# Local attention: the queries' rotation sum on GpSimd, keys and queries normalised in two operations on VectorE

## The edit

The add of the sine and cosine products is split. Its query half goes to GpSimd, behind the inverse norm of the same tile and with a new semaphore `q_sum`; its key half stays on VectorE at the old place. The norm multiplication is split too: the keys' half stays at the old place in the step, and the queries' half comes after the weighting and the output addition, just ahead of the squared norms. TensorE waits for the keys' half (`krot_ready`) before it turns the keys, and for the queries' half (`rot_ready`) before it turns the queries.

```diff
@@ -265,6 +265,8 @@
         q_rot = sem("q_rot")
         k_rot = sem("k_rot")
         rot_sum = sem("rot_sum")
+        q_sum = sem("q_sum")
+        krot_ready = sem("krot_ready")
         mx_ready = sem("mx_ready")
         rs_ready = sem("rs_ready")
         hT_ps = sem("hT_ps")
@@ -541,6 +543,8 @@
                     if m:
                         pool.wait_ge(rot_ready, m)
                     inverse_norm(b_rn[:], b_ss[:]).then_inc(b_rn_ready, 1)
+                    pool.wait_ge(q_rot, 2 * m + 2)
+                    G.tensor_tensor(b_ra[:, 0:INNER], b_ra[:, 0:INNER], b_rb[:, 0:INNER], ALU.add).then_inc(q_sum, 1)
                     pool.drain()
 
                 def b_step(k):
@@ -1112,8 +1116,8 @@
 
                 def b_sine(i, a):
                     m, at = l * STEPS_B + i, l * UPS + i % UPS
-                    if a and m:
-                        dve.wait_ge(rot_sum, m)
+                    if m:
+                        dve.wait_ge(rot_sum if a else q_sum, m)
                     here = slice(a * INNER, (a + 1) * INNER)
                     swapped = qk_home(l, i, a).rearrange(halves, h=HEADS, b=2)[:, :, ::-1, :]
                     mult(b_rb[:, here].rearrange(halves, h=HEADS, b=2), swapped,
@@ -1129,18 +1133,22 @@
 
                 def b_rotated(i):
                     m = l * STEPS_B + i
-                    dve.wait_ge(q_rot, 2 * m + 2)
                     dve.wait_ge(k_rot, 2 * m + 2)
-                    V.tensor_tensor(b_ra[:], b_ra[:], b_rb[:], ALU.add).then_inc(rot_sum, 1)
-
-                def b_normalised(i):
+                    V.tensor_tensor(b_ra[:, INNER:], b_ra[:, INNER:], b_rb[:, INNER:], ALU.add).then_inc(rot_sum, 1)
+
+                def b_normalised(i, a):
                     m = l * STEPS_B + i
-                    dve.wait_ge(rot_sum, m + 1)
-                    dve.wait_ge(b_rn_ready, m + 1)
-                    if m:
-                        dve.wait_ge(qT_ps, m)
-                    mult(b_qk_rot[:].rearrange(heads, d=DIM), b_ra[:].rearrange(heads, d=DIM),
-                         b_rn[:].unsqueeze(2).broadcast_to([P, 2 * HEADS, DIM])).then_inc(rot_ready, 1)
+                    here = slice(a * INNER, (a + 1) * INNER)
+                    if a:
+                        dve.wait_ge(rot_sum, m + 1)
+                        dve.wait_ge(b_rn_ready, m + 1)
+                        if m:
+                            dve.wait_ge(qT_ps, m)
+                    else:
+                        dve.wait_ge(q_sum, m + 1)
+                    mult(b_qk_rot[:, here].rearrange(heads, d=DIM), b_ra[:, here].rearrange(heads, d=DIM),
+                         b_rn[:, a * HEADS:(a + 1) * HEADS].unsqueeze(2).broadcast_to([P, HEADS, DIM])
+                         ).then_inc(krot_ready if a else rot_ready, 1)
 
                 def b_maximum(i):
                     m = l * STEPS_B + i
@@ -1181,11 +1189,13 @@
                     if 0 <= k - 3 < TILES:
                         b_sums_inverted(k - 3)
                     if 0 <= k - 1 < TILES:
-                        b_normalised(k - 1)
+                        b_normalised(k - 1, 1)
                     if 0 <= k - 3 < TILES:
                         b_weighted(k - 3)
                     if 0 <= k - 4 < TILES:
                         b_added(k - 4)
+                    if 0 <= k - 1 < TILES:
+                        b_normalised(k - 1, 0)
                     if k < TILES:
                         b_squared_norms(k)
                         b_sine(k, 1)
@@ -1276,7 +1286,8 @@
                     a_projected(last - 1)
                     b_rotated(0)
                     a_outputs(last)
-                    b_normalised(0)
+                    b_normalised(0, 1)
+                    b_normalised(0, 0)
                     b_squared_norms(1)
                     b_sine(1, 1)
                     b_sine(1, 0)
@@ -1549,13 +1561,14 @@
 
                 def b_turned(i):
                     m = l * STEPS_B + i
-                    pe.wait_ge(rot_ready, m + 1)
+                    pe.wait_ge(krot_ready, m + 1)
                     if i:
 
                         pe.wait_ge(p_exp, 2 * m)
                     elif l:
                         pe.wait_ge(xc_ready, (l + 1) * STEPS_C)
                     b_turn(i, 1, wide[2][:, 0:512]).then_inc(kT_ps, 1)
+                    pe.wait_ge(rot_ready, m + 1)
                     b_turn(i, 0, wide[2][:, 512:1024]).then_inc(qT_ps, 1)
 
                 def b_masks(u):
```

## The computation

```python
q = l2norm(q) * qs
k = l2norm(k) * ksc
q, k = rotary_xpos(q, k)          # q*cos*scale + rotate_half(q)*sin*scale; k likewise, with /scale
o = local_attention(q, k, v)      # windows of 64, scores, softmax, weighted values
x = x + o.transpose(0, 2, 1, 3).reshape(b, n, INNER) @ wo
```

## The kernel as it stood

| | before |
|---|---|
| time, median of 3 | 524.53 us (524.46 to 525.29) |
| the profiled execution: time, span | 525.19 us, 523.4 us |
| granted TensorE clock, mean | 0.991 |
| TensorE matmul busy | 481.6 us (92%) |
| VectorE busy | 443.0 us (85%) |
| ScalarE busy | 334.6 us (64%) |
| GpSimd busy | 252.3 us (48%) |
| stage B, layer 0 and layer 1 (starts of the score maxima) | 174.2 to about 301 us, then to 472.7 us |

### Its profile

One profiled execution on the slowest core, in us unless ns is written; L12 is line 12 of the kernel. 1 busy time (PEld: TensorE's weight loads), 2 busy tenths in 40 slices (PEclk: granted clock), 3 DMA queues, 4 the chain that ended last, 5 costly groups with the idle time before them and its releaser, 6 DMA issues.

```text
span 523.4 us, 13813 instructions
## 1 busy us (share of the span) xinstructions
PE 481.6 (92%) x5324; PEld 355.6 (68%) x5324; DVE 443.0 (85%) x935; ACT 334.6 (64%) x775; POOL 252.3 (48%) x232
## 2 busy tenths in 40 slices
PE   7679998999998789899999999988999999999993
PEld 3356665656655557677777789856787777778992
DVE  6757779787889999999999867699999999995775
ACT  3436555545454568687888774458788888876352
POOL 4586886696615534343434333243342433422376
PEclk9989999999999999999999999999999999999997
DMA  6400000000000101121212202001121311211002
GB/s 175 135 1 3 2 1 2 2 1 3 2 1 1 43 22 43 26 47 27 48 27 46 47 10 83 1 20 43 23 46 25 94 43 29 48 36 22 4 11 71
DMA packets 21837, 17.19 MB, mean 33 GB/s; under 512 B 9698, under 2 KB 17292, under 8 KB 21772
## 3 DMA queue, kind: packets, MB, share of 16 engines
q1 hardware_dynamic: 21772, 16.31, 12.7%
HBM read 5.69 MB, written 1.05 MB: 13 GB/s over the span
## 4 chain that ended last, share of the span: by engine, by line
PE 44%; POOLq 20%; DVE 14%; issue 12%; POOL 5%; ACT 3%; DVEq 1%; DMA 1%; SPq 0%; ACTq 0%
POOLq L481 17%; PE wide L1521 7%; PE wide L1667 5%; PE bank L1632 4%; PE wide L1547 4%; PE wide L1611 4%; PE wide L1580 4%; PE bank L1521 3%; DVE b_ra L1134 2%; PE bank L1622 2%; DVE b_qk_rot L876 2%; PE wide L1598 2%; PE bank L1598 2%; PE wide L1677 2%; ACT b_p L755 2%
## 5 line engine op out<-in xcount | busy, mean ns | idle before, releaser
L480 POOL TENSOR_TENSOR b_rn<-b_ss,power 128x16 f32<-128x16 f32 x32 | 93.4, 2919 | 154.4 <-DVE b_ss L1127 154.4
L755 ACT ACTIVATE b_p<-wide,b_mx 128x128 f32<-128x128 f32 x256 | 69.5, 382 | 44.7 <-DVE b_mx L1150 44.7
L480 POOL TENSOR_TENSOR a_rn<-a_ss,power 128x64 f32<-128x64 f32 x7 | 74.4, 10636 | 22.5 <-DVE a_ss L944 22.5
L1521 PE MATMUL wide<-b_wqkv,hT 128*128 128x512 f32 x126 | 66.4, 616 | 3.8 <-DVE b_ra L876 2.9
L1385 PE MATMUL wide<-a_f 64*128 64x128 f32 x768 | 52.8, 285 | 7.2 <-issue 5.1
L1385 PEld LDWEIGHTS wide<-a_f 64*128 64x128 f32 x768 | 46.9, 192 | 18.1 <-issue 16.8
L624 ACT ACTIVATE a_S<-wide 128x512 f32<-128x512 f32 x32 | 19.1, 597 | 49.5 <-PE wide L1385 49.5
L1547 PEld LDWEIGHTS wide<-ident,b_qk_rot 128*128 128x128 f32 x256 | 29.1, 141 | 25.6 <-DVE b_qk_rot L876 15.8
L1667 PE MATMUL wide<-c_hT,c_w 128*128 128x256 f32 x192 | 46.4, 379 | 0.0
L1150 DVE TENSOR_REDUCE b_mx<-wide 128x8 f32<-128x1024 f32 x32 | 39.0, 1219 | 5.4 <-PE wide L1580 4.2
L1127 DVE TENSOR_REDUCE b_ss<-b_sq 128x16 f32<-128x1024 f32 x32 | 39.0, 1219 | 5.2 <-ACT b_sq L731 2.4
(11 more groups left out here) (167 smaller groups left out, 1106.6 us busy)
## 6 DMA issues: line engine op xcount, KB each, us to landing
b_vb<-b_v SPq DMA_DIRECT2D x64, 130.0 KB, 2.4
b_wqkv<-L_ffn_wqkv SPq DMA_DIRECT2D x2, 768.0 KB, 5.2
result<-xn SPq DMA_DIRECT2D x8, 128.0 KB, 1.8
xs<-xs SPq DMA_DIRECT2D x32, 31.8 KB
c_w<-L_ffn_w SPq DMA_DIRECT2D x4, 170.5 KB
x<-L_attn_x SPq DMA_DIRECT2D x1, 512.0 KB, 5.3
b_wo<-L_ffn_wo SPq DMA_DIRECT2D x2, 256.0 KB, 6.1
x<-L_attn_x SPq DMA_DIRECT2D x2, 128.0 KB, 2.4
```

What stands on the lines that cost most here:

```text
L480: G.tensor_tensor(out, x, power[:, 0:1].broadcast_to(list(out.shape)), ALU.pow)
L755: last = nc.scalar.activation(b_p[:, h], wide[2][:, h * KEYS:(h + 1) * KEYS], ACT.Exp, bias=b_mx[:, h:h + 1], scale=-1.0)
L1521: return T.matmul(out, hT[:, i // UPS % 2, at:at + P], b_wqkv[:, a * INNER:(a + 1) * INNER], start=True, stop=True)
```

## On the chip

Slower: a run takes 1.6% more time than it did.

The kernel takes 533.55 us (533.09 to 534.02, 4 runs) against 524.71 us before (4 runs): ratio 1.0164, 95% interval 1.0152 to 1.0176. It is slower by 8.8 us.

What follows compares the result with a forecast made beforehand. The prediction took TensorE, VectorE and a loop through ScalarE to bound stage B together at about 8.25 us a step, leaving only the edges: 524.5 + 0.9 - 1.1 = 524.3 us, range 521.8 to 526.4.

Steps and rivals of the forecast that it cites:

- TensorE, VectorE and a loop through ScalarE meet at 8.25 us a step, so relief of VectorE gives nothing.: Steady part of stage B: three cycles meet at about 8.25 us; VectorE's saved 0.5 us becomes a wait for the squares.
- loop through ScalarE: Stage B, one step: score maximum, exponentials, squares, squared norms, sines, cosines, next maximum; about 8.25 us.
- The faster way: Layers' edges: VectorE, not the loop, sets some 14 steps, 14 x 0.5 us, giving 517.5 us; chance of faster 0.32.
- Half of a 1215 ns add leaves VectorE, 0.5 us a step are left over.: Each stage B step: VectorE loses about 0.6 us of add, pays about 0.1 us for the split multiplication.
- The way to a slower time: GpSimd's 1.5 us add stretches VectorE operations 0.1 us beyond their 0.5 us over 32 steps: 528.6 us; chance of slower 0.27.
- GpSimd's add takes 1.5 us and is done a microsecond before it is wanted.: Each step: 512 columns take twice the 728 ns of 256, ending about 1 us before the late query multiplication.
- The edges: First tile of layer 0 costs 0.9 us; start of layer 1 and both layers' tails give back 1.1 us.
- The tails: Ends of both layers: shorter VectorE work gives back about 0.3 us each.
- the start of layer 1: Beginning of layer 1: shorter VectorE work gives back about 0.5 us.

## Afterwards

### Why the prediction was wrong

The prediction was 524.3 us, within 521.8 to 526.4 us, with no change beyond 0.2% as the likeliest case (0.41). Measured were 533.55 us against 524.71 us, a ratio of 1.0164 (1.0152 to 1.0176).

**The main cause.** GpSimd's add of the queries' half starts 0.06 to 0.08 us ahead of VectorE's add of the keys' half in most steps. In one of them it is, from the start of the squared norms, 4.59 us to the one (266.73 to 271.32, through the inverse norm) and 4.65 us to the other (to 271.38, through sines, cosines and score maximum). Both read two tensors in SBUF, and VectorE's add waits for the other: it takes 1.75 us instead of 0.68 us for 512 columns, in 24 of 32 tiles. VectorE becomes the limit of the step, which goes from 8.25 to 8.45 us. Four measurements show it. With the sum back on VectorE and the rest of the change kept, the kernel took 526.43 us and a step 8.26 us. With nothing changed in the kernel before but an add of two spare tensors on GpSimd at that place, it took 547.7 us, VectorE's add of 1024 columns 2.29 instead of 1.22 us, and a step 8.91 us. With a fill on GpSimd at that place, as long as the add but reading nothing, it took 525.23 us, and VectorE's add kept its 1.22 us. And with the whole change kept but the weighting, which reads PSUM, put beside GpSimd's add in place of the key add, it took 527.11 us and a step 8.26 us.

**"TensorE, VectorE and a loop through ScalarE meet at 8.25 us a step, so relief of VectorE gives nothing."** That relief gives nothing held. With the weighting first, VectorE did get its relief, it waited 0.31 us a step for ScalarE's squares, and the step stayed at 8.26 us. But the three don't meet at one length. In the kernel before, the maxima on VectorE came every 8.02 us between 228 and 252 us, with 0.10 us of waiting for the squares in each step, so the loop through ScalarE closes in 8.02 us. TensorE's score matmuls came every 8.25 to 8.30 us, from 217 us on. VectorE was using up a lead, and from about 252 us on it followed TensorE's 8.25 us. That TensorE shows no gap doesn't tell this: it is shown busy for 8.44 of 8.44 us in a step of the changed kernel too, where VectorE is the limit. The faster way, in which VectorE sets 14 steps at the layers' edges, didn't happen either: with the weighting first the first steps of layer 0 took 8.54, 9.89 and 8.53 us, against 8.54, 9.88 and 8.54 us before.

**"Half of a 1215 ns add leaves VectorE, 0.5 us a step are left over."** This is the step that failed, and its sign was wrong. The operation was costed by its size alone, 0.6 us. Beside GpSimd's add it took 1.75 us. VectorE's work in a full step is 8.45 us without a gap; take off the 1.07 us of waiting and it is 7.38 us, 0.87 us under the 8.25 us. So 0.87 us of each 1.07 us were hidden, and 0.20 us were seen in each step that had taken 8.25 us. Where VectorE's steps had taken 8.02 us (228 to 252 us) they grew by up to 0.43 us. In the two profiles, 7.9 us apart, the first maximum comes 0.37 us later, the rest of layer 0 takes 3.39 us more (129.33 against 125.94 us from the first maximum to the last) and layer 1 4.12 us more (125.93 against 121.81 us).

**The way to a slower time.** The prediction gave a slower time a chance of 0.27 and named this mechanism for it, GpSimd's reading and writing stretching the VectorE operations beside it. It allowed for a stretch of 0.6 us a step, 0.1 us more than the 0.5 us that VectorE was to have in hand, and put the time at 528.6 us. Both sizes were too small, and their errors went against each other: the stretch was 1.07 us and the room 0.87 us, so that 0.20 us a step came out. The prediction took no number from a row for the stretch. One was in the trace of the kernel before. The timeline of the first tile there has a two-column add on GpSimd that starts 0.06 us behind the start of VectorE's multiplication of 1024 columns (168.35 us, 1.23 us long):

```profile
168.41 1.22 POOL L474 TENSOR_TENSOR st<-st,power 128x2 f32<-128x2 f32 x1 [0.16 <-issue]
```

and the same operation has this mean in stage C (groups of the kernel before, 205 to 340 us), where it mostly has no such neighbour:

```profile
L474 POOL TENSOR_TENSOR c_st<-c_st,power 128x2 f32<-128x2 f32 x8 | 1.6, 195 | 14.5 <-DVE c_st L1202 14.5
```

Two columns took 1.22 us and ended at 169.63 us, 0.05 us behind VectorE's operation. In that row GpSimd came second and waited for the whole of VectorE's operation; in the changed kernel VectorE comes second. Had the prediction taken the same wait for VectorE, it would have had 1.2 us a step instead of 0.6 us. With only 0.5 us in hand that would have given 524.5 + 0.9 + 32 x 0.7 = 547.8 us, too much this time: the room has to be sized as well as the wait.

The Trainium skill states the rule on its page "SBUF — State Buffer", in the section "Who interferes with whom": a VectorE instruction with two inputs in SBUF contends with a GpSimd instruction that reads SBUF, and not with one that only writes it. These runs agree with it: the add of two spare tensors on GpSimd cost VectorE's add 1.07 us, and the fill of 1408 columns cost nothing (525.23 us, ratio 1.0004). The weighting, which has only one of its two inputs in SBUF, kept its 0.69 us. GpSimd's power over 16 columns doesn't fit it; that is told at the end.

**"GpSimd's add takes 1.5 us and is done a microsecond before it is wanted."** Measured 1.27 us, done at 272.59 us and wanted at 274.58 us. The queries' half never came too late in the steady part.

**The edges.** In the first tile the prediction had the queries' multiplication wait for GpSimd's add, 0.9 us in all. From the first to the second squared norms it is 6.91 us (162.96 to 169.87) against 5.84 us before (163.65 to 169.49), so 1.07 us. The size was nearly right by luck, as nothing waited for GpSimd's result: the keys' multiplication lay beside GpSimd's add and took 1.68 us instead of 0.68 us, and when it ended GpSimd's add had been done for 0.54 us. It is the collision of the main cause once more.

The tails were to give 0.3 us each and the start of layer 1 0.5 us. The last step of layer 0, from the 15th maximum to the last, takes 7.37 us before, 8.32 us after, and 7.80 us with the sum whole on VectorE. So instead of 0.3 us won, 0.95 us were lost in each layer. 0.52 us of this went with GpSimd's add. The other 0.43 us go with the split: the queries' half comes behind the weighting and the output addition, and the last scores wait for it. From the last maximum of layer 0 to the first of layer 1 it is 50.73 us before and 50.74 us after, so nothing was won there.

**What stays open.** Of the 1.5 us that remained with the sum whole on VectorE, the two tails account for 0.9 us. Another 0.41 us appear between the 6th and the 15th maximum of layer 0 (73.69 us before, 74.10 us with the sum whole on VectorE). They had been lost earlier, on TensorE: its scores start 0.15 us later for the first tile (172.07 against 171.92 us), 0.64 us later for the fourth (199.65 against 199.01 us), and still 0.66 us later for the 15th (292.33 against 291.67 us). In the step of the fourth tile TensorE waits 0.33 us for the late query half, where before it turned keys and queries in one go. VectorE's maxima show this delay only once its lead is used up. No run moved the query half alone, so this part is read from the traces and not tested. Whether it is one read port, or what else of SBUF the two engines meet at, is argued from what reads and what writes; the runs don't show the hardware.

### What to carry to other kernels

Before an operation is moved from VectorE to GpSimd, look at what VectorE will be doing at that moment. If that has two SBUF inputs and the moved operation reads SBUF, the two can run one behind the other, as they did here for 7.1 of the 8.8 us; put a VectorE operation that takes one of its two inputs from PSUM beside it. Beyond that, an operation that is moved off an engine only shortens the step if that engine's chain ends last, and a pair of such operations that overlap in the old trace gives the size of the wait ahead of time. To turn the wait into a time, the idle time that the engine already has in a step must be counted too.

### What the runs showed of the hardware

VectorE's add ended 0.54 to 0.55 us behind the end of GpSimd's add for 512 columns, with an overlap of 1.21 us as with one of 0.67 us. So it gets hardly anywhere while the other runs. GpSimd's add kept its 1.263 to 1.272 us in all 32 instances.

Not every GpSimd operation holds VectorE up for its whole length. In the first tile after the change VectorE's key add runs in the middle of GpSimd's power over 16 columns, which lasts from 164.25 to 167.15 us, and is not stretched:

```profile
164.25 2.90 POOL L482 TENSOR_TENSOR b_rn<-b_ss,power 128x16 f32<-128x16 f32 x1 [5.36 <-DVE b_ss L1131]
...
165.32 0.66 DVE L1137 TENSOR_TENSOR b_ra<-b_ra,b_rb 128x512 f32<-128x512 f32 x1
```

The power reads SBUF too, 16 columns and one column that is repeated. The Trainium skill, on its page "SBUF — State Buffer" in the section "SBUF: two separate sides", has whichever of the two starts first, a VectorE instruction with two SBUF inputs or a GpSimd instruction that reads SBUF, hold the shared ports for the whole instruction. Here the two-input add ran unhindered through 0.66 us of a 2.90 us instruction, so for this one the measurement goes another way. That the power has read its few columns early and then only computes is an explanation that no run here tested.
